# Asking for the experts' weights behind the tables without waiting for the tables to land

### What does this kernel compute?

```python
x = x + attn(layernorm(x), Wq, bq, Wk, bk, Wv, bv, Wo, bo)      # causal, 16 heads of 8
x = x + ffn(layernorm(x), gate_w, w_gate, w_up, w_down)
# ffn: logits = x @ gate_w.T; sel = argmax; rw = sigmoid(max)
#      for each expert e: xs = x * (rw * (sel == e))
#                         out += (xs @ w_up[e].T * silu(xs @ w_gate[e].T)) @ w_down[e].T
```

### Which lines change?

The sync engine no longer waits for the tables' semaphore between asking for the tables and asking for the experts' weights. The three transfers are then issued one after the other. Nothing else differs.

```diff
             sp.dma_start(front_f[:], front).then_inc(front_in, 16)
             sp.dma_start(table_f[:], tables).then_inc(later_in, 16)
-            sp.wait_ge(later_in, 16)
             sp.dma_start(expert_f[:], experts).then_inc(expert_in, 16)
```

### What does the profiler show before the change?

How to read it: one execution, slowest core, us unless ns; L and a number is a source line. 1 busy time by engine, 2 the same in 40 slices (tenths; PEclk the granted TensorE clock), 3 DMA queues, 4 the chain that set the end, 5 groups by cost and what they waited for, 6 DMA issues and landing times.

```text
span 109.7 us, 4192 instructions; the slowest of 8 cores (107.2 to 109.7 us)
## 1 busy us (share of the span) xinstructions
PE 99.7 (91%) x1818; PEld 66.0 (60%) x1818; DVE 74.4 (68%) x156; ACT 56.9 (52%) x129; POOL 23.5 (21%) x58
## 2 busy tenths in 40 slices
PE   5979998949989997998899999998999999989991
PEld 4758996734654652553653576582456667768790
DVE  5015579999699899799989845757988002165751
ACT  3100164334147887551298753887778999314210
POOL 3004397992910300001030100011010100112000
PEclk9999999997699999999999999999999999999999
DMA  1992530009759990002000010002100000000001
GB/s 31 223 283 100 166 127 0 0 3 143 150 106 92 241 149 0 9 6 48 0 0 6 10 38 6 0 18 60 24 6 6 0 6 9 0 6 0 0 0 51
DMA packets 12243, 5.82 MB, mean 53 GB/s; under 512 B 11200, under 2 KB 11584, under 8 KB 12224
## 3 DMA queue, kind: packets, MB, share of 16 engines
q1 hardware_dynamic: 11936, 4.76, 23.0%
q10 hardware_dynamic: 288, 0.79, 2.3%
HBM read 2.53 MB, written 0.26 MB: 25 GB/s over the span
## 4 chain that ended last, share of the span: by engine, by line
PE 60%; DVE 19%; DMA 10%; issue 5%; POOL 3%; ACT 0%; DVEq 0%; POOLq 0%
PE ps L1313 14%; DVE top_p L1042 9%; PE ps L1253 9%; PE ps L1282 8%; PE ps L1399 7%; DMA front_f<-front 6%; PE ps L1153 4%; DMA rows_m<-tok 4%; DVE low_top L1044 2%; PE ps L1213 2%; PE ps L1411 2%; PE ps L1392 1%; PE ps L1261 1%; DVE rest L991 1%; PE ps L1326 1%
## 5 line engine op out<-in xcount | busy, mean ns | idle before, releaser
L882 ACT ACTIVATE prob<-ps 128x512 f32<-128x512 f32 (+2 forms) x80 | 39.7, 562 | 10.6 <-PE ps L1292 6.5
L1042 DVE TENSOR_REDUCE top_p<-ps 128x2 f32<-128x1024 f32 (+3 forms) x32 | 31.6, 1020 | 5.4 <-PE ps L1261 2.9
L1313 PE MATMUL ps<-prob,v_all 128*9 128x128 f32 (+3 forms) x480 | 23.8, 295 | 0.6 <-issue 0.6
L1153 PE MATMUL ps<-still 128*128 128x256 bf16 x108 | 16.8, 312 | 1.2 <-DVE still L926 1.2
L1253 PE MATMUL ps<-rows 48*64 48x512 bf16 (+3 forms) x192 | 16.6, 346 | 1.1 <-DVE top_p L1042 0.4
L1282 PE MATMUL ps<-rows_m,rows 50*64 50x128 bf16 (+3 forms) x480 | 16.2, 233 | 0.8 <-DMA rows_m<-tok 0.5
L1282 PEld LDWEIGHTS ps<-rows_m,rows 50*64 50x64 bf16 x480 | 9.5, 106 | 8.2 <-ACT prob L882 2.9
L1313 PEld LDWEIGHTS ps<-prob,v_all 128*9 128x9 f32 x480 | 9.2, 89 | 8.1 <-issue 5.0
L1153 PEld LDWEIGHTS ps<-still 128*128 128x128 bf16 x108 | 11.4, 111 | 4.4 <-DVE still L926 1.2
L1044 DVE TENSOR_REDUCE low_top<-ps 128x2 f32<-128x768 f32 (+3 forms) x16 | 12.2, 816 | 1.3 <-PE ps L1261 1.1
L784 POOL CAST tok<-low_top 128x8 bf16<-128x8 f32 (+1 forms) x10 | 2.1, 212 | 45.0 <-DVE low_top L1052 36.9
(11 more groups left out here) (122 smaller groups left out, 126.5 us busy)
## 6 DMA issues: line engine op xcount, KB each, us to landing
expert_f<-experts SPq DMA_DIRECT2D x1, 768.0 KB, 5.0
table_f<-tables SPq DMA_DIRECT2D x1, 553.0 KB, 9.1
x_sb<-x ACTq DMA_DIRECT2D x1, 512.0 KB, 9.3
front_f<-front SPq DMA_DIRECT2D x1, 384.0 KB, 6.8
x_sb<-x ACTq DMA_DIRECT2D x1, 256.0 KB, 7.0
out<-y SPq DMA_DIRECT2D x1, 128.0 KB, 3.2
out<-y SPq DMA_DIRECT2D x2, 64.0 KB, 1.6
rows<-tok SPq DMA_TRANSPOSE x6, 5.4
```

What stands on the lines that cost most here:

```text
L882: a_.activation(prob[:, i % NB, r, 0:2 * cols], ps[:, PLACE["load", i][r], 0:2 * cols], ACT.Exp, scale=SCALE).then_inc(done[signal(e)], 1)
L1042: v.tensor_reduce(top_p[:, n, :, j, a], scores, AX.X, ALU.max).then_inc(done[signal(e)], 1)
L1153: mm(ps[:, into, HQ:], still[:, 0:P], still[:, HQ:], start=start, stop=True, skip_group_check=True)
L1313: last = mm(ps[32 * g:32 * g + VCOLS, BANK_V, q0:q0 + cols], v_all[:, j, u * GH + g, :], prob[:, i % NB, r, at + s * cols:at + (s + 1) * c ...
```

### How fast was the old version?

| what | value |
|---|---|
| measured time | 110.53 us |
| the profiled execution: its own time, its span | 111.47 us, 109.7 us |
| PE, DVE, ACT, POOL busy | 91%, 68%, 52%, 21% of the span |
| spans of the 8 cores | 107.2 to 109.7 us |
| granted TensorE clock, mean of each core | 0.982 to 1.000 |
| front, 384 KB, from issue to landing | 6.8 us |
| first part of x, 256 KB, from issue to landing | 7.0 us |
| sync queue's wait for the tables | 8.7 us |

### What was expected?

The first 16 us were taken as bound by what lands, then by a chain of short dependent steps. With 0 us gained and 0 to 0.3 us lost, the forecast was 110.6 us, range 109.8 to 111.9.

### Did it help?

The edit hardly moved the run time (+0.49%).

The changed kernel takes 111.22 us (median of 20 runs, 110.85 to 116.18), the kernel before in the same comparison 110.91 us (20 runs). The ratio is 1.0049 with a 95% interval of 1.0025 to 1.0073: half a microsecond slower, clear of noise and within 1%. The profiled execution took 111.58 us, and its slowest core, now core 4, has a span of 109.8 us.

The account below looks back on a forecast made before the run.

Parts of the forecast that it names:

- An earlier landing of the weights is worth nothing.: Experts' weights, landing at about 15.3 us, are first read shortly before 73.82 us, over 50 us later: gain 0 us.
- Contention is what it can cost.: 768 KB queued from about 1.6 us, beside the second part of x: x and tables land 0 to 0.8 us later.
- The weights can overtake little: DMA traffic has thinned to 63 GB/s by 9 to 10 us, so the weights overtake little of tables or x.
- Slack of 0.8 us behind the tables: Tables land at 10.3 us and their first matmul starts at 11.10, behind other matmuls, 0.8 us later.
- 0 to 0.3 us lost: The predicted net loss for the whole kernel, with 0 us gained, giving 110.6 us.
- The second part of x has slack enough.: It lands at 10.5 us and the keys made from it start at 12.01, 1.5 us later.
- `front` is ahead and safe.: The load front has no slack, but stands ahead of the experts' weights in its queue.
- The other side: Weights hold tables back about 2.5 us, some 1.7 us reaches the end: 112.2 us; slower by over 1% had chance 0.22.

### Why was the prediction right, and where it missed?

The forecast was 110.6 us in a range of 109.8 to 111.9, most likely within 1% of before and leaning to slower. Measured were 111.22 us, 0.49% above before (interval 0.25 to 0.73%). The main cause of that half microsecond is that the experts' 768 KB now move while one core of each pair of neighbouring cores still fetches its tables. This is the late core, on which `front` lands at 6.3 to 7.8 us; on the other, the early core, it lands near 5. On the four late cores the tables land at 11.13 us and not at 10.13, and TensorE waits for them.

The delay of the tables shows in every profile with all 768 KB early (10.98 to 11.18 us on average over the late cores, against 9.98 to 10.13 without them); the size of its effect on the time is less well known. The change measured a second time gave +0.34% (0.01 to 0.68%), and a kernel whose loads landed as before (the queue waits for the second part of x too) gave +0.30% (-0.02 to +0.61%). The range of the forecast, 2.1 us wide, would have held most of what contention could do; the forecast loss of 0 to 0.3 us was the sharper statement.

- **An earlier landing of the weights is worth nothing.** This held. The weights landed 2 us earlier (13.3 instead of 15.3 us) and are first read 50 us later, at 63.4 us on core 1 of the kernel before. (The prediction put the first reader shortly before the first store at 73.82 us and the margin at over 50 us; it was 48.) Asked for a little later still, behind the second part of x too, the kernel took 111.14 us against 111.09, with no gain or loss that the cores' spans show.
- **Contention is what it can cost.** This held, and it is the bytes: with the wait kept and a spare copy of the weights fetched at once, the tables landed at 11.08 us on the late cores; with the weights on the other queue, where nothing stands behind the tables, at 10.98; with only a third of the bytes at once, at 10.46.
- **"The weights can overtake little": this missed.** The step took the low rate of 63 GB/s from 9 to 10 us on core 1 for the end of tables and x together, with little time left in which the weights could come in between. But the tables' last packets ran to 9.82 us there, while the neighbour's were done at 9.34 (8.86 in the changed kernel), and the neighbour's weights, once they were queued, moved from 7.80 us on. The delay was put at 0 to 0.8 us and measured 1.0 for the tables and 1.25 for the second part of x. How much of it is the neighbour's traffic and how much the core's own was not tried; both overlap the tables' tail. On the early cores the own weights' packets too began 1.1 to 1.5 us before the last packet of the tables, and the tables landed only 0.1 us later than before; that speaks for the neighbour, and shows no more.
- **Slack of 0.8 us behind the tables: mis-sized.** It was read from core 1, where `front` landed latest (7.53 us), so TensorE reached the tables' matmuls late and they had long landed. The slack is the gap between two loads, and `front` moves from execution to execution. On the other late cores of the same profile it was about 0.5, 0.6 and 0.8 us. In the profiled execution of the kernel that waits for the second part of x too, where `front` landed at 6.43 us on core 4, the tables landed at 10.08 and their first matmul began at 10.13: no slack at all.
- **0 to 0.3 us lost: too small by the first comparison.** This is the delay minus the slack. On the late cores the first matmul on the tables came 0.38 us later (11.18 against 10.80) in the changed kernel's profile, though `front` had landed 0.63 us earlier in it, and the end 0.5 us later by the ratio (0.3 to 0.8; the second time 0.0 to 0.8). One pair of profiles alone would prove little, as on the early cores, where TensorE waited less than 0.1 us for the tables, that matmul moved by 0.46 us (10.08 to 10.54). But it began at 11.01 to 11.24 us on the late cores in all five profiles with late tables, and at 10.56 to 10.80 in the other three. That late tables alone do this was shown: with 256 KB fetched ahead of them and no early weights, the tables landed at 11.19 us, x at 9.89, and the slower core of each pair took 0.40 ± 0.19 us more, though the ratio alone (0.9990 to 1.0067) would not show it.
- **The second part of x has slack enough.** This held. It landed 1.25 us later, at 11.56, and its keys began at 12.12 us on the slowest core, in order behind the tables' matmuls.
- **`front` is ahead and safe.** This held: 6.48 us after, 7.11 before, and 6.66 to 7.06 us in the other kernels, with no sign of a delay.
- **The other side was 112.2 us, by tables held back 2.5 us.** Its mechanism, and not the one the forecast counted on, was the one that acted; the delay was 1.0 us. So the forecast of "within 1%" came true because this mechanism was small, not because it was absent.

Why a delay of 1.0 us is not 1.0 us at the end: part of it was slack; and the early cores do not feel it (tables at 9.71 us against 9.61). On all four of them TensorE came to the tables' matmuls without idling. On core 0 `front` landed at 4.84 us, and its first matmul began at 7.31, behind the matmuls on zeros; the first 33 of these took 6.30 us here and 5.46 in the profile of before. The granted clock also has a hand in which core is slowest. In the changed kernel's profile, core 7 was later than core 4 at the second half's root on GpSimd (14.12 us, against 13.91 on core 4), but its granted clock was 1.000 over the span (the level of 2.4 GHz), while core 4 was granted 0.50 (the level of 1.2 GHz) from 24.5 to 31.3 us:

```profile
core 4: 109.8 us, clock 0.969
...
core 7: 108.5 us, clock 1.000
```

Core 4 lost some 1.5 us to core 7 between that root and the end (95.9 us against 94.4). That is three times the effect of the change and unrelated to it as far as the runs show: reduced stretches occur in the kernel before as well, and the mean granted clock was 0.9915 with the change and 0.9913 before, over all cores of the 12 and 22 runs behind the second ratio.

### What carries over to other kernels?

A transfer that nobody waits for is not free when it is started early: ask which transfers are still under way, on the neighbouring core too, and whether somebody is waiting for those. A wait that seems only to delay a request can be a throttle, and holding back bulk that is first read 50 us later costs nothing. Read the slack between two loads on every core, and as a difference of two things that both vary, not from the slowest core of one profile.

### What did the runs show of the hardware?

- Two neighbouring cores did not get their first loads at the same pace. In all eight profiles, on every pair, `front` (384 KB on each) landed between 4.6 and 5.5 us on one core and between 6.3 and 7.8 us on the other, and the roles changed between executions. Nothing in the kernel sets this. The raw times of the traces have one thing that goes with it, in all 32 pairs: on the late core the first instruction comes 11.8 to 12.8 us after its first recorded DMA packet, on the early core 25 us to 4.9 ms after. That would fit an early core that had been waiting for its neighbour, but what makes a core late was not tried.
- Both loads that ended last were drawn out by the added traffic, whichever queue it was on. On the late cores the tables went from 10.13 to 11.08 us with the added traffic on their queue and to 10.98 with it on the other. The Trainium skill, DMA: Bandwidth & Descriptors, "Issuing engines are not separate DMA queues", says that transfers started by different engines run on the same 16 DMA engines and interleave. The trace agrees: moving the request to the other queue changed the landing by 0.1 us.
- Queueing 768 KB behind a transfer in the same queue does not keep its packets behind it: on core 1 of the changed kernel they started at 8.98 us, and the last packets of the tables ended at 10.83.
